# Products of a batch in two parts on four column tiles, loads of 1 MB, transposes in two steps

## The diff under test

A unit becomes 32 batches: 1 MB, 16 rows (8 KB) a partition, in 4 buffers. It is transposed in two steps of eight features, each with its own ScalarE copy of the same size as before. Each batch's product becomes two: rows 0 to 31 against all 64 columns, and rows 32 to 63 against columns 32 to 63, each into its own 32 partitions; with the even and odd batch these are four column tiles. The products and evictions of a unit come in two parts of 16 batches. TensorE transposes one unit and then multiplies the one before it. `xt_sb` has 2 buffers of twice the size. The five warm-up matmuls and their zeros are gone, and VectorE clears the whole of `gram_ps` at the start. The first unit's load is cut into 256, 256 and 512 KB.

```diff
     HF = F // 2
-    FPP = 8
+    FPP = 16
     UB = P * FPP // F
     HP = P // 2
+    STEPS = 2
+    TB = FPP // STEPS
+    PARTS = 2
     UNITS = B // UB
-    PAIRS = UB // 2
-    GU = BLK // PAIRS
+    PAIRS = UB // 2 // PARTS
+    GP = BLK // PAIRS
+    GU = GP // PARTS
     GROUPS = UNITS // GU
...
-    XS, TS, XTS, GS, QS = 8, 4, 4, 4, 2
+    XS, XTS, GS, QS = 4, 2, 4, 2
     BODY = QS * SU
...
     BG = BODY // GU
     PBODY = 2 * GU
-    STEP = TS // 2
     PTURNS = UNITS // PBODY
-    WARM = 5
...
+    QF = F // 2
...
     assert UNITS == TURNS * BODY == PTURNS * PBODY
...
-    FIRST_AT = {5: (0, 1), 7: (2, 3), 9: (4,)}
+    FIRST_AT = {2: (0, 1), 3: (2, 3), 4: (4,)}
     x_units = x.rearrange("(u b) (g t) d -> u (b g) (t d)", b=UB, t=FPP)
...
         upper = sb("upper", [P, QS, SG, N0])
         lower = sb("lower", [P, QS, SG, N1])
         ident = sb("ident", [P, P])
-        zeros = sb("zeros", [P, P])
-        xt_ps = ctx.enter_context(nc.psum_tensor("xt_ps", [P, TS, FPP, HP], fp32))
+        xt_ps = ctx.enter_context(nc.psum_tensor("xt_ps", [P, STEPS, 2, TB, HP], fp32))
         gram_ps = ctx.enter_context(nc.psum_tensor("gram_ps", [P, GS, F, PAIRS], fp32))
...
-        zeroed = sem("zeroed")
         padded = sem("padded")
-        loaded_head = sem("loaded_head")
+        loaded_head = [sem(f"loaded_head{n}") for n in range(STEPS)]
         loaded = [sem(f"loaded{s}") for s in range(XS)]
         begun = sem("begun")
         transposed = sem("transposed")
...
             def body(turn):
                 for k in range(BODY):
                     if known(turn) and turn * BODY + k == 0:
-                        c = FPP // 2 * D
-                        sp.dma_start(x_sb[:, 0, 0:c], x_units[0, :, 0:c]).then_inc(loaded_head, 16)
-                        sp.dma_start(x_sb[:, 0, c:], x_units[0, :, c:]).then_inc(loaded[0], 16)
+                        c = TB // 2 * D
+                        for n in range(2):
+                            sp.dma_start(x_sb[:, 0, n * c:n * c + c], x_units[0, :, n * c:n * c + c]).then_inc(loaded_head[n], 16)
+                        sp.dma_start(x_sb[:, 0, 2 * c:], x_units[0, :, 2 * c:]).then_inc(loaded[0], 16)
                         continue
                     if not (known(turn) and turn * BODY + k < XS):
-                        sp.wait_ge(transposed, 2 * (turn * BODY + k - XS + 1))
+                        sp.wait_ge(transposed, 2 * STEPS * (turn * BODY + k - XS + 1))
                     sp.dma_start(x_sb[:, k % XS, :], x_units[turn * BODY + k]).then_inc(loaded[k % XS], 16)
             turns(sp, body)
...
         @block.tensor
         def _(pe):
-            def transposes(k, t0, t1):
+            def transposes(k, n, t0, t1):
                 for t in range(t0, t1):
+                    c = (n * TB + t) * D
                     for half in range(2):
                         p0 = half * HP
-                        last = nc.tensor.transpose(xt_ps[:, (2 * k + half) % TS, t, :],
-                                                   x_sb[p0:p0 + HP, k % XS, t * D:(t + 1) * D],
+                        last = nc.tensor.transpose(xt_ps[:, n, half, t, :], x_sb[p0:p0 + HP, k % XS, c:c + D],
                                                    ident[p0:p0 + HP, p0:p0 + HP])
-                        if t == FPP - 1:
+                        if t == TB - 1:
                             last.then_inc(transposed, 1)
             def transpose_unit(turn, k):
                 pe.wait_ge(loaded[k % XS], 16 * (turn * (PBODY // XS) + k // XS + 1))
-                pe.wait_ge(moved, 2 * (turn * PBODY + k) + 2)
+                for n in range(STEPS):
+                    pe.wait_ge(moved, 2 * (STEPS * (turn * PBODY + k) + n) + 2)
+                    pe.sem_inc(begun, 1)
+                    transposes(k, n, 0, TB)
+            def gram_unit(turn, k):
+                pe.wait_ge(moved, 2 * STEPS * (turn * PBODY + k + 2))
+                for part in range(PARTS):
+                    n = k * PARTS + part
+                    pe.wait_ge(evicted, turn * PBODY * PARTS + n + 1)
+                    for m in range(PAIRS):
+                        for h in range(2):
+                            c = (2 * (part * PAIRS + m) + h) * F
+                            for i0 in range(0, F, QF):
+                                p0 = h * F + i0
+                                last = nc.tensor.matmul(gram_ps[p0:p0 + QF, n % GS, i0:F, m],
+                                                        xt_sb[:, k % XTS, c + i0:c + i0 + QF],
+                                                        xt_sb[:, k % XTS, c + i0:c + F], start=True, stop=True)
+                    last.then_inc(grams, 1)
+            pe.wait_ge(ident_ready, 1)
+            for n in range(STEPS):
+                pe.wait_ge(loaded_head[n], 16)
                 pe.sem_inc(begun, 1)
-                transposes(k, 0, FPP)
-            def gram_unit(turn, k):
-                pe.wait_ge(moved, TS + 2 * (turn * PBODY + k + 1))
-                pe.wait_ge(evicted, turn * PBODY + k + 1)
-                for m in range(PAIRS):
-                    for h in range(2):
-                        xb = xt_sb[:, k % XTS, (2 * m + h) * F:(2 * m + h + 1) * F]
-                        last = nc.tensor.matmul(gram_ps[h * F:(h + 1) * F, k % GS, :, m], xb, xb,
-                                                start=True, stop=True)
-                last.then_inc(grams, 1)
-            def step(turn, k0):
-                for k in range(k0, k0 + STEP):
-                    transpose_unit(turn, k)
-                for k in range(k0 - 1, k0 + STEP - 1):
-                    gram_unit(turn, k)
-            pe.wait_ge(zeroed, 1)
-            for n in range(WARM):
-                nc.tensor.matmul(gram_ps[:, 0, 0:P // PAIRS, :], zeros[:, :], zeros[:, :], start=True, stop=True)
-            pe.wait_ge(ident_ready, 1)
-            pe.wait_ge(loaded_head, 16)
-            pe.wait_ge(moved, 2)
-            pe.sem_inc(begun, 1)
-            transposes(0, 0, FPP // 2)
+                transposes(0, 0, n * TB // 2, (n + 1) * TB // 2)
             pe.wait_ge(loaded[0], 16)
             pe.sem_inc(begun, 1)
-            transposes(0, FPP // 2, FPP)
-            transpose_unit(0, 1)
-            gram_unit(0, 0)
+            transposes(0, 1, 0, TB)
             with pe.Fori(0, PTURNS - 1) as turn:
-                for k0 in range(STEP, STEP + PBODY, STEP):
-                    step(turn, k0)
-            for k0 in range(STEP, PBODY, STEP):
-                step(PTURNS - 1, k0)
+                for k in range(1, PBODY + 1):
+                    transpose_unit(turn, k)
+                    gram_unit(turn, k - 1)
+            for k in range(1, PBODY):
+                transpose_unit(PTURNS - 1, k)
+                gram_unit(PTURNS - 1, k - 1)
             gram_unit(PTURNS - 1, PBODY - 1)
         @block.scalar
         def _(act):
             def move_unit(turn, k):
-                act.wait_ge(transposed, 2 * (turn * BODY + k + 1))
-                if not (known(turn) and turn * BODY + k < XTS):
-                    act.wait_ge(grams, turn * BODY + k - XTS + 1)
-                b = 2 * k % TS
-                dst = xt_sb[:, k % XTS, :].rearrange("d (h c t) -> d h c t", h=2, t=FPP)
-                nc.scalar.copy(dst, xt_ps[:, b:b + 2, :, :].rearrange("d h t c -> d h c t")).then_inc(moved, 2)
+                rows = xt_sb[:, k % XTS, :].rearrange("d (h c n t) -> d n h c t", h=2, n=STEPS, t=TB)
+                for n in range(STEPS):
+                    act.wait_ge(transposed, 2 * (STEPS * (turn * BODY + k) + n + 1))
+                    if n == 0 and not (known(turn) and turn * BODY + k < XTS):
+                        act.wait_ge(grams, PARTS * (turn * BODY + k - XTS + 1))
+                    nc.scalar.copy(rows[:, n, :, :, :], xt_ps[:, n, :, :, :].rearrange("d h t c -> d h c t")).then_inc(moved, 2)
             def pack_first(turn, n, g1, only=None):
...
                         if k % SU == behind % SU:
                             pack_first(turn, k // SU - 1 - behind // SU, SG, only)
-            act.sem_inc(moved, TS)
+            act.sem_inc(moved, 2 * STEPS)
             body(0)
             body(1)
             with act.Fori(2, TURNS) as turn:
...
         @block.vector
         def _(dve):
-            nc.vector.memset(zeros[:, :], 0.0).then_inc(zeroed, 1)
-            dve.sem_inc(evicted, GS)
+            nc.vector.memset(gram_ps[:, :, :, :], 0.0).then_inc(evicted, GS)
             nc.vector.memset(square[:, :, :, HF * F:SQ], 0.0).then_inc(padded, 1)
-            def evict_unit(turn, k):
-                dve.wait_ge(grams, turn * BODY + k + 1)
-                g = k // GU
-                if k % GU == 0 and not (known(turn) and turn * BG + g < 2):
+            def evict_part(turn, n):
+                dve.wait_ge(grams, turn * BODY * PARTS + n + 1)
+                g = n // GP
+                if n % GP == 0 and not (known(turn) and turn * BG + g < 2):
```

(19 more changed lines are left out.)

## The program it belongs to

```python
# x: (2048, 64, 128) float32
_IU, _JU = np.triu_indices(64, k=1)
gram = jnp.einsum('bfd,bgd->bfg', x, x)
return gram[:, _IU, _JU]
```

## Where the time went without the edit

| | before |
|---|---|
| median of 3 runs | 233.23 us (232.59 to 233.61) |
| the profiled execution, its own time | 233.38 us |
| its span in the profile | 231.6 us |
| TensorE (PE) busy | 210.1 us, 91% |
| weight loads (PEld) busy | 199.6 us, 86% |
| VectorE (DVE) busy | 159.0 us, 69% |
| ScalarE (ACT) busy | 171.4 us, 74% |
| GpSimd (POOL) busy | 173.1 us, 75% |
| mean rate of the DMA engines | 362 GB/s |
| chain that ended last: products (L222) | 52% of the span |
| chain that ended last: transposes (L204) | 31% of the span |

### One profiled run, no edit

One profiled execution on the slowest core, in us unless ns is written; L12 is line 12 of the kernel. 1 busy time (PEld: TensorE's weight loads), 2 busy tenths in 40 slices (PEclk: granted clock), 3 DMA queues, 4 the chain that ended last, 5 costly groups with the idle time before them and its releaser, 6 DMA issues.

```text
span 231.6 us, 14918 instructions
## 1 busy us (share of the span) xinstructions
PE 210.1 (91%) x6154; PEld 199.6 (86%) x6154; DVE 159.0 (69%) x179; ACT 171.4 (74%) x236; POOL 173.1 (75%) x499
## 2 busy tenths in 40 slices
PE   6677899999999999999999999999999999999700
PEld 5676899999999999999999999999999999999700
DVE  0127477788786767677787767676778767666992
ACT  0563379696978877796969787787959597777882
POOL 1000077898979797989979797979889796979980
PEclk9999999999999999999999999999999999999975
DMA  6999689999999999999999999999999999998075
GB/s 173 405 413 377 205 285 348 361 378 390 391 417 413 415 413 413 414 407 416 413 408 397 416 409 413 409 416 413 411 373 375 418 389 415 366 404 231 6 200 156
DMA packets 22878, 83.80 MB, mean 362 GB/s; under 512 B 3152, under 2 KB 3856, under 8 KB 22864
## 3 DMA queue, kind: packets, MB, share of 16 engines
q1 hardware_dynamic: 19184, 69.06, 76.9%
q0 software_dynamic: 3584, 14.45, 17.6%
q10 hardware_dynamic: 96, 0.13, 0.2%
HBM read 67.11 MB, written 16.52 MB: 361 GB/s over the span
## 4 chain that ended last, share of the span: by engine, by line
PE 82%; DMA 8%; ACT 4%; issue 3%; SPq 1%; ACTq 0%
PE gram_ps L222 52%; PE xt_ps L204 31%; DMA x_sb<-x 8%; ACT lower L139 3%; ACT upper L139 1%; ACT xt_sb L260 0%; SPq L178 0%; SPq L174 0%; SPq L173 0%; ACTq L132 0%; SPq L177 0%; ACTq L269 0%; ACTq L257 0%
## 5 line engine op out<-in xcount | busy, mean ns | idle before, releaser
L260 ACT COPY xt_sb<-xt_ps 128x1024 f32<-128x1024 f32 x128 | 123.5, 1016 | 48.4 <-issue 36.3
L222 PE MATMUL gram_ps<-xt_sb 128*64 128x64 f32 x4096 | 134.9, 224 | 3.5 <-issue 3.5
L222 PEld LDWEIGHTS gram_ps<-xt_sb 128*64 128x64 f32 x4096 | 125.7, 138 | 8.1 <-issue 3.8
L308 DVE COPY gram_sb<-gram_ps 128x512 f32<-128x512 f32 x128 | 82.0, 676 | 61.8 <-PE gram_ps L222 61.8
L139 POOL COPY upper<-square 128x216 f32<-128x216 f32 (+7 forms) x197 | 91.5, 464 | 30.0 <-DVE square L318 28.7
L204 PE MATMUL xt_ps<-ident,x_sb 64*128 64x64 f32 x2048 | 80.9, 228 | 3.9 <-DMA x_sb<-x 3.7
L204 PEld LDWEIGHTS xt_ps<-ident,x_sb 64*128 64x128 f32 x2048 | 71.7, 141 | 9.6 <-issue 5.1
L318 DVE STREAM_TRANSPOSE square<-gram_sb 128x2048 f32<-128x2048 f32 x32 | 74.0, 2311 | 5.0 <-ACT upper L139 2.3
L139 POOL COPY lower<-square 128x124 f32<-128x124 f32 (+3 forms) x240 | 69.7, 290 | 3.7
L139 ACT COPY upper<-square 128x252 f32<-128x252 f32 (+4 forms) x75 | 44.0, 587 | 1.1
L120 POOL DMA_DIRECT2D out<-upper x28 | 15.0, 540 | 18.2 <-ACT upper L139 18.2
(11 more groups left out here) (3 smaller groups left out, 0.3 us busy)
## 6 DMA issues: line engine op xcount, KB each, us to landing
x_sb<-x SPq DMA_DIRECT2D x127, 512.0 KB, 8.9
out<-upper POOLq DMA_DIRECT2D x28, 380.0 KB, 6.1
out<-lower POOLq DMA_DIRECT2D x28, 124.0 KB, 7.3
out<-upper SPq DMA_DIRECT2D x2, 380.0 KB, 3.9
out<-upper SPq DMA_DIRECT2D x4, 190.0 KB, 2.6
x_sb<-x SPq DMA_DIRECT2D x2, 256.0 KB, 3.0
out<-lower SPq DMA_DIRECT2D x2, 124.0 KB, 3.7
out<-lower SPq DMA_DIRECT2D x2, 62.0 KB, 2.0
```

Source lines behind the costliest of these rows:

```text
L222: last = nc.tensor.matmul(gram_ps[h * F:(h + 1) * F, k % GS, :, m], xb, xb, start=True, stop=True)
L260: nc.scalar.copy(dst, xt_ps[:, b:b + 2, :, :].rearrange("d h t c -> d h c t")).then_inc(moved, 2)
L308: nc.vector.tensor_copy(gram_sb[:, g % 2, :, m:m + PAIRS], gram_ps[:, k % GS, :, :]).then_inc(evicted, 1)
```

## Measured

Slower: a run takes 4.8% more time than it did.

The kernel after took 244.51 us (median of 4 runs, 244.33 to 245.69) beside 233.42 us for the kernel before (4 runs, 232.59 to 235.03): a ratio of 1.048, with a 95% interval of 1.041 to 1.054. It is slower by about 11 us.

The account below looks back on a forecast made before the run. The prediction took TensorE to bound the kernel, with the loads close behind: 64 periods of 4.35 us make 278 us, plus 24 us for start and tail, 302 us. It forecast 300 us, range 227 to 314 us.

Parts of the forecast that it names:

- How the products run: TensorE's products: two records of one product run consecutively, delaying the next tile; 32 batches go from 2.02 to 3.2 us.
- The other case: TensorE's four column tiles run independently, 32-column products hide, period stays 3.1 us, ending near 228 us; faster had chance 0.22.
- The start: Start, 20 to 30 us stretch with DMA at 257 GB/s, and tail: 28.6 us before, 24 us after.
- The direction: Whole kernel's time: slower with chance 0.71, same 0.07, faster 0.22.
- The larger loads: Loads, together with the missing warm-up matmuls: worth a few us, at the kernel's ends only.
- The loads as the second bound: Loads close behind TensorE, 414 GB/s against 413 GB/s with loads alone, so a faster TensorE could gain little.

## Review

### Why the change made the kernel slower, and where the prediction failed

The main cause is the instruction stream of TensorE. The split doubles the instructions of the products, and TensorE stands still, or runs at a lower clock behind a pause (granted clock 0.61 from 18 to 22 us), where this code runs for the first time: at the start of the loop and in the copy of the loop body behind it. The queue that brings its instructions moved 10 packets of 256 instructions instead of 6, and TensorE's pauses that no semaphore explains sum to 11.9 us in the kernel after, the 0.30 us at each return of the loop included, and to 0.8 us with the products put back. Put back alone, the 64x64 products bring the kernel from 244.5 to 230.2 us; the split alone takes the old kernel from 233.3 to 250.1 us; with the lower product left out, at the old number of instructions and still on 32-column tiles, the time is 229.5 us; with the copy behind the loop replaced by one more pass of the loop it is 239.3 us.

- **How the products run.** The prediction took the two records of a product to hold up the next tile's product, so that the time follows the columns: 32 batches were to go from 2.02 to 3.2 us, the period (transposes and products of 32 batches) from 3.17 to 4.35 us, and the kernel to 300 us. This step failed. The 32 batches' products took 1.92 us and the period was 3.06 us: the tiles overlap, and the 32-column products hide behind the 64-column ones. The old pace, 63 ns a product, is explained by either order, so it could not carry the choice between them.
- **The other case.** The prediction had named independent tiles with a period of 3.1 us as its strongest way to the other side, at 228 us. The mechanism was right and the time was not, because the price of the instructions was missing from it: the prediction counted four records a batch instead of two and gave the fetching of them no term. With the lower product of each batch left out, which saves 0.01 us of a block of 1.92 us, the kernel took 229.5 us instead of 244.5, so the instructions are the difference.
- **The start.** The prediction read the stretch at 20 to 30 us, where the DMA falls to 257 GB/s, as part of the start and asked no further. In the trace of the kernel before, TensorE pauses there for 1.96 us in the middle of a block, with no semaphore behind it: a first sign of the price that the split then raised.
- **The direction** was forecast as slower and came out slower, but for another reason, and by 11 us instead of 67. That it came out right is luck.
- **The larger loads** were put at a few us at the ends. With the old products the rest of the change brings 3.1 us (233.34 to 230.21 us). About half is in the first 40 us (329 instead of 314 GB/s, and 0.8 us of pauses instead of 3.5), the rest from 40 to 200 us (407 instead of 403 GB/s). Which part of the change does it, the 8 KB runs, the order of the units or the start, was not tried.
- **The loads as the second bound.** The prediction read TensorE and the loads as level, so that a faster TensorE could gain little. That held: TensorE needed 12.64 us for 128 batches instead of 12.74, and its waits for x rose from 3.7 to 11.6 us, most of the rise from 117 us on. With the lower product left out TensorE was idle for 3.3 us of the stretch from 40 to 200 us, and the rate rose only to 410 GB/s, from 407 with the products put back.

The sum goes by the profiled spans of the kernel after (242.7 us) and of the run with 64x64 products (228.6 us), 14.1 us apart. In the first 40 us the transfers fall behind by 1.5 MB (292 instead of 329 GB/s), 3.6 us at 407 GB/s, since a buffer comes free for the next load only when TensorE has transposed it. The pauses and the slow stretches behind the loop are 6.3 us: the 5.2 us that came back when that code was gone, and the 1.15 us of transposes that the run did in addition. From 40 to 200 us the DMA engines move 397 instead of 407 GB/s, 1.6 MB or 3.9 us. Together 13.8 us. The third of these terms is measured but not explained. The DMA engines' busy share was 1.00 in both runs, so they moved less while busy. The pause of 0.30 us at each return of the loop and the loss of the loads' lead may both have a part, but with that pause four units still took no more than 12.64 us; neither was tried alone.

### What to carry to other kernels

Count the instructions of the busiest engine as a cost of their own: splitting an operation that already overlaps may cost nothing in the array and still lose at every stretch of code that runs for the first time. Look in the profile for pauses called "issue" in the middle of a block and for the packets of the instruction queue beside them; a program end that is a copy of the loop body is new code at the worst place, where no later work makes up for it. Here such a copy showed no pause with 64x64 products and cost 6.3 us with the split products. And where two bounds are level, as TensorE and the loads are here, time lost by one at the start was not made up later by a small gain of the other.

### What the runs showed of the hardware

- Column tiles of 32 overlap well: 128 records of float32 products in 1.92 us are 15 ns a record, each with a weight load, while a single record lasts 207 to 223 ns; 64 records took 1.91 us.
- A new block of 256 TensorE instructions can cost a pause of 2.27 us, even where the DMA engines are nearly idle: in the kernel after they moved 50 GB/s in the slice around that pause. With the split alone one pause was 3.45 us. A loop body of 1,280 records needed no packet again from 40 to 200 us. "Runtime: NRT & Kernel Launch" of the Trainium skill, section "Instruction fetch mechanics", gives TensorE an instruction memory of 128 KiB, which fits that; the same section's note of two blocks only, which it works out for 32 KiB, does not.
- A return of the loop cost 0.30 us with that body; with 64x64 products and 1,536 records in the body the trace shows no such pause.
- A pause can have an echo. Behind the pause of 2.27 us the granted clock of the 5 us from 220 us was 0.75, a mixture of the levels of 1.2 and 2.4 GHz, and 32 transposes took 1.97 us instead of 1.22 us. Behind the pause of 1.96 us in the kernel before, the granted clock stayed at 1.00.
